# Graph layers of a 4096-node network: products with the first weights made from h directly and added on VectorE, in place of stored halves of h accumulated in PSUM

**Profiler page.** The page is one execution under the profiler, slowest core; times in us unless marked ns, Lnnn a source line. Parts: engine busy times, 40 slices in busy tenths (PEclk is TensorE's granted clock), DMA queues, the critical chain, the costliest instruction groups (busy, mean ns, idle before and its releaser), DMA issues.

```text
span 1186.2 us, 14885 instructions
## 1 busy us (share of the span) xinstructions
PE 1159.5 (98%) x5349; PEld 966.2 (81%) x5349; DVE 992.7 (84%) x925; ACT 625.5 (53%) x828; POOL 59.8 (5%) x112
## 2 busy tenths in 40 slices
PE   4999999999999999999999999999899999999997
PEld 4888888888888888888888888887788888888886
DVE  7977878778887788888988888887998989889986
ACT  6555556555565553354454544544466666565331
POOL 1000000000000000000000000000000000000000
PEclk9999999999999999999999999999999999999999
DMA  9768888888898868898998999999899999998631
GB/s 355 255 243 311 310 312 314 313 318 298 308 325 310 314 228 301 309 320 302 317 336 301 315 336 313 320 298 368 316 381 359 364 379 360 351 393 300 220 133 62
DMA packets 102552, 363.83 MB, mean 307 GB/s; under 512 B 11280, under 2 KB 11856, under 8 KB 102480
## 3 DMA queue, kind: packets, MB, share of 16 engines
q1 hardware_dynamic: 88832, 314.09, 73.5%
q0 software_dynamic: 13648, 48.80, 11.8%
HBM read 305.14 MB, written 57.70 MB: 306 GB/s over the span
## 4 chain that ended last, share of the span: by engine, by line
PE 92%; DVE 4%; DMA 1%; issue 1%; ACT 1%; SPq 0%; DVEq 0%
PE main L1094 30%; PE main L1095 29%; PE main L1096 29%; PE made L1096 1%; PE made L1094 1%; PE made L1095 1%; DVE lo L755 1%; DVE lo_last L755 1%; DMA raw<-adj_t 1%; DVE stats L763 1%; PE made L1164 1%; DMA x_all<-x_rows 1%; ACT x_all L572 0%; PE turned L1111 0%; DVE acc L819 0%
## 5 line engine op out<-in xcount | busy, mean ns | idle before, releaser
L1096 PE MATMUL main<-lo,g_hi 128*128 128x512 f32 x1280 | 498.7, 390 | 0.0
L1094 PE MATMUL main<-hi,g_hi 128*128 128x512 f32 x1200 | 469.8, 392 | 1.2 <-DVE lo_last L755 1.2
L1095 PE MATMUL main<-hi,g_lo 128*128 128x512 f32 x1200 | 467.0, 389 | 0.0
L755 DVE TENSOR_TENSOR lo<-raw,hi 128x1024 fp32r<-128x1024 f32 x256 | 312.8, 1222 | 125.3 <-PE main L1096 121.8
L673 ACT ACTIVATE hi<-raw 128x1024 fp32r<-128x1024 f32 x256 | 270.3, 1059 | 278.6 <-PE main L1096 219.8
L1096 PEld LDWEIGHTS main<-lo,g_hi 128*128 128x128 f32 x1280 | 240.6, 188 | 50.6
L1094 PEld LDWEIGHTS main<-hi,g_hi 128*128 128x128 f32 x1200 | 225.3, 188 | 49.2 <-issue 2.5
L1095 PEld LDWEIGHTS main<-hi,g_lo 128*128 128x128 f32 x1200 | 225.4, 188 | 45.1
L819 DVE SCALAR_TENSOR_TENSOR acc<-raw,acc 128x1024 f32<-128x1024 f32 x120 | 146.0, 1217 | 0.7
L1094 PE MATMUL main<-hi_last,g_hi 128*128 128x512 f32 x336 | 131.8, 392 | 6.1 <-DVE lo_last L755 4.0
L1095 PE MATMUL main<-hi_last,g_lo 128*128 128x512 f32 x336 | 131.3, 391 | 0.0
(11 more groups left out here) (144 smaller groups left out, 1106.6 us busy)
## 6 DMA issues: line engine op xcount, KB each, us to landing
raw<-adj_t SPq DMA_DIRECT2D x280, 512.0 KB, 5.9
rows_late<-adj_rows SPq DMA_DIRECT2D x64, 512.0 KB, 8.0
inc_mem<-made SPq DMA_DIRECT2D x46, 512.0 KB, 6.6
h_old<-h_mem POOLq DMA_DIRECT2D x32, 512.0 KB, 6.9
nat<-adj_rows SPq DMA_DIRECT2D x32, 512.0 KB, 5.5
xblk<-adj_rows SPq DMA_DIRECT2D x32, 512.0 KB, 5.7
raw_first<-inc_mem SPq DMA_DIRECT2D x22, 512.0 KB, 6.1
raw_first<-adj_t SPq DMA_DIRECT2D x22, 512.0 KB, 6.0
```

The source lines that it names most:

```text
L755: return nc.vector.tensor_tensor(dest, value, high.bitcast(f32), ALU.subtract)
L1094: nc.tensor.matmul(dest, stationary[HI], moving[HI], start=start, stop=False)
L1095: nc.tensor.matmul(dest, stationary[LO], moving[HI], start=False, stop=False)
L1096: return nc.tensor.matmul(dest, stationary[HI], moving[LO], start=False, stop=stop)
```

**Timings so far.**

- time, median of 3 runs: 1189.45 us (1188.73 to 1190.9)
- the profiled execution's own time: 1187.97 us
- its span: 1186.2 us
- TensorE matmul busy: 1159.5 us (98%)
- TensorE weight load busy: 966.2 us (81%)
- VectorE busy: 992.7 us (84%)
- ScalarE busy: 625.5 us (53%)
- GpSimd busy: 59.8 us (5%)
- mean DMA rate: 307 GB/s
- granted TensorE clock: 0.998 of full speed
- chain that ended last: TensorE 92%, VectorE 4%, DMA 1%, ScalarE 1%, issue 1%

**Computes.**

```python
def gc_layer(x, adj, W):
    return concatenate([x, adj @ x], axis=1) @ W

h = maximum(layernorm(x), 0)
h = relu(gc_layer(h, adj, W1))
h = relu(gc_layer(h, adj, W2))
x = x + h
h = maximum(layernorm(x), 0)
head = (adj > 0) / maximum(sqrt(sum((adj > 0) ** 2, axis=-1)), 1e-12)
inc = adj + head
x = x + (inc @ h) / sum(inc, axis=-1)
```

**Modification.** The products with the first weights are no longer accumulated in `main` with the chunks. In the head, `h @ W1a` of block b-1 is made behind the transposes of block b into `main[:, 1]`, which group 0 does not use; ScalarE copies it into the room of `x_all` of that block. `times_wb` uses one buffer (`made`) in place of two. In the first layer, `h_new @ W2a` is made at chunk 5 into `turned`, copied by ScalarE at chunk 8 and stored to DRAM (`y_mem`). VectorE adds the copy to the group's result at `TAKE` and in `take_x`. In the first layer the relu on ScalarE reads that sum, and the low half of h is made at chunk 2. The stores and loads of the halves of h (`h_mem`) are gone. The last block's x and degrees get a place of their own, and the block before it is finished at the last pair of chunks in place of the fifth; the first pairs of the last product have other buffers in another order.

```diff
-TAKE, MAKE, SPLIT_MADE_HI, SPLIT_MADE = 1, 3, 6, 7
+TAKE, SPLIT_TAKEN, MAKE, SPLIT_MADE_HI, SPLIT_MADE = 1, 2, 3, 6, 7
+MAKE_Y, LEAVE_Y = 5, 8
...
@@ sync
-            for b in range(NB):
-                store_head(b)
-                for c in head_chunks(b - 1):
-                    if c + RING < NC:
-                        load(c + RING)
-            for n in range((NB - 1) * HEAD_CHUNKS + RING, NC):
+            for n in range(RING, NC):
                 load(n)
...
@@ gpsimd
-            def load_h(q, k):
...
-            def store_h(q):
...
+            def store_y(q):
+                pool.wait_ge(y_ready, NB + q)
+                pool.dma_start(y_mem[q - 1, :, :], y_old[:, :, :].rearrange("p k n -> p (k n)")
+                               ).then_inc(y_stored, 16)
+
+            def load_y(b):
+                pool.wait_ge(y_stored, 16 * NB)
+                if b:
+                    pool.wait_ge(xblk_ready, b)
+                pool.dma_start(y_old[:, :, :].rearrange("p k n -> p (k n)"), y_mem[b, :, :]).then_inc(y_loaded, 16)
...
@@ scalar
+            def head_y(b):
+                if b < 0:
+                    return
+                act.wait_ge(y_done, b + 1)
+                nc.scalar.activation(y_first(b), main[:, 1, :, :], ACT.Copy).then_inc(y_ready, 1)
...
                 if c == TAKE:
-                    act.wait_ge(chunk_done, q * NC)
+                    act.wait_ge(z_ready, q)
                     if q > 1:
-                        act.wait_ge(h_stored, (q - 1) * 16)
                         act.wait_ge(made_done, q + (NB - 1))
-                    nc.scalar.activation(h_new[:, HI, :, :], main[:, half, :, :], ACT.Relu).then_inc(h_hi_ready, 1)
+                        act.wait_ge(y_done, q + (NB - 1))
+                    nc.scalar.activation(h_new[:, HI, :, :], y_first(b), ACT.Relu).then_inc(h_hi_ready, 1)
+                if c == LEAVE_Y:
+                    act.wait_ge(y_done, NB + q)
+                    if q > 1:
+                        act.wait_ge(y_stored, 16 * (q - 1))
+                    nc.scalar.activation(y_old[:, :, :], turned[:, :, :], ACT.Copy).then_inc(y_ready, 1)
...
@@ vector
                 if c == TAKE:
+                    dve.wait_ge(chunk_done, q * NC)
+                    dve.wait_ge(y_ready, q)
+                    nc.vector.tensor_tensor(y_first(b), main[:, half, :, :], y_first(b), ALU.add).then_inc(z_ready, 1)
+                if c == SPLIT_TAKEN:
                     dve.wait_ge(h_hi_ready, q + NB)
-                    lo_of(h_new[:, LO, :, :], main[:, half, :, :], h_new[:, HI, :, :],
-                          relu=True).then_inc(h_lo_ready, 1)
+                    lo_of(h_new[:, LO, :, :], y_first(b), h_new[:, HI, :, :], relu=True).then_inc(h_lo_ready, 1)
...
             def take_x(q):
+                b = q - NB - 1
                 dve.wait_ge(chunk_done, q * NC)
+                dve.wait_ge(y_loaded, 16 * (b + 1))
+                nc.vector.tensor_tensor(y_old[:, :, :], main[:, b % 2, :, :], y_old[:, :, :], ALU.add
+                                        ).then_inc(z_ready, 1)
+                dve.wait_ge(z_ready, q)
                 dve.wait_ge(xblk_loaded, (q - NB) * 16)
-                nc.vector.scalar_tensor_tensor(out=xblk[:, :, :], in0=main[:, (q - 1) % 2, :, :], scalar=0.0,
+                nc.vector.scalar_tensor_tensor(out=xblk[:, :, :], in0=y_old[:, :, :], scalar=0.0,
                                                in1=xblk[:, :, :], op0=ALU.max, op1=ALU.add).then_inc(xblk_ready, 1)
...
-                if b and j == FINISH:
+                if j == (NP - 1 if b == NB - 1 else FINISH) and b:
                     after_hyper(2 * NB + b)
...
@@ tensor
             def head_times(b):
                 pe.wait_ge(h_lo_ready, b + 1)
-                if b >= 2:
-                    pe.wait_ge(g_lo_ready, b - 1)
-                times_wb(made_of[b % 2], [head_part(part, b).rearrange("p (k n) -> p k n", k=K)
-                                          for part in (HI, LO)])
...
+                if b == 0:
+                    pe.wait_ge(w_lo_ready, 1)
+                else:
+                    pe.wait_ge(g_lo_ready, b)
+                times_wb(made, head_h(b))
...
+            def head_times_wa(b):
+                if b < 0:
+                    return
+                if b == 0:
+                    pe.wait_ge(w_lo_ready, 2)
+                else:
+                    pe.wait_ge(y_ready, b)
+                times_wa(main[:, 1, :, :], head_h(b), WA_1)
+
+            def times_wa(dest, h, place):
                 for f in range(K):
-                    weight = [m[:, k, f * P:(f + 1) * P] for m in w_of[place]]
-                    ins = three(main[:, q % 2, f, :], weight, [h_old[:, s, :] for s in (HI, LO)], False, False)
-                ins.then_inc(h_used, 1)
+                    for k in range(K):
+                        ins = three(dest[:, f, :], [m[:, k, f * P:(f + 1) * P] for m in w_of[place]],
+                                    [part[:, k, :] for part in h], k == 0, k == K - 1)
+                ins.then_inc(y_done, 1)
...
+                if c == MAKE_Y:
+                    pe.wait_ge(cols_taken, q)
+                    if q == 1:
+                        pe.wait_ge(y_ready, NB)
+                    times_wa(turned, [h_new[:, s, :, :] for s in (HI, LO)], WA_2)
...
-                if c in WA_AT:
-                    times_wa(q, WA_AT.index(c))
...
             for b in range(NB):
                 head_turn(b)
+                head_times_wa(b - 1)
                 head_products(b - 2)
-                if b == 0:
-                    pe.wait_ge(w_lo_ready, 1)
                 head_times(b)
+            head_times_wa(NB - 1)
```

More of the change, by code:

```diff
@@ L36 @@
 PLACES = 4
-WA_AT = (4, 9)
-TAKE, MAKE, SPLIT_MADE_HI, SPLIT_MADE = 1, 3, 6, 7
+TAKE, SPLIT_TAKEN, MAKE, SPLIT_MADE_HI, SPLIT_MADE = 1, 2, 3, 6, 7
+MAKE_Y, LEAVE_Y = 5, 8
 TURN, SUM, MEAN, SQUARE, VAR, ROOT, RSTD, NORM, SPLIT_NORM = 2, 5, 6, 8, 9, 10, 11, 12, 14
@@ L70, in late_at, with gnn_kernel @@
     return 5 + (45 * j) // PIECES
-def gnn_kernel(nc, adj_t, adj_rows, x_rows, x_cols, w, out, h_mem, x1_mem, rn_mem, rd_mem, inc_mem):
+def gnn_kernel(nc, adj_t, adj_rows, x_rows, x_cols, w, out, y_mem, x1_mem, rn_mem, rd_mem, inc_mem):
     f32, f32r = mybir.dt.float32, mybir.dt.float32r
@@ L108, in gnn_kernel @@
             w_2 = sb("w_2", [P, 2, K, D], f32r, graph_only)
-            h_old = sb("h_old", [P, 2, BW], f32r, graph_only)
+            y_old = sb("y_old", [P, K, BW], f32, graph_only)
         with ExitStack() as made_only:
             made_1 = sb("made_1", [P, CW], f32, made_only)
+            sb("made_rest", [P, CW], f32, made_only)
             made_2 = sb("made_2", [P, CW], f32, made_only)
@@ L157, in gnn_kernel @@
         made_place = [acc[:, :], made_1[:, :], made_2[:, :], made_3[:, :]]
-        rd_row = acc[:, 0:BW]
+        rd_row, rd_last = acc[:, 0:BW], acc[:, BW:CW]
+        x_last = made_3[:, :].rearrange("p (k n) -> p k n", k=K)
         rn_first = nat[:, :, :].rearrange("p t d -> p (t d)")[:, 0:BW]
@@ L185, in gnn_kernel @@
         h_lo_ready = sem("h_lo_ready")
-        h_stored = sem("h_stored")
-        h_loaded = sem("h_loaded")
-        h_used = sem("h_used")
+        y_done = sem("y_done")
+        y_ready = sem("y_ready")
+        y_stored = sem("y_stored")
+        y_loaded = sem("y_loaded")
+        z_ready = sem("z_ready")
         turned_done = sem("turned_done")
-        head_stored = [sem(f"head_stored{s}") for s in range(HEAD_RING)]
         made_done = sem("made_done")
@@ L223, in gnn_kernel @@
         rd_loaded = sem("rd_loaded")
+        last_loaded = sem("last_loaded")
         product = sem("product")
@@ L245, in head_part, with y_first @@
             return h_head[:, part, b % HEAD_RING, :]
+        def y_first(b):
+            return x_all[:, b, :, :].rearrange("p t d -> p (t d)").rearrange("p (k n) -> p k n", k=K)
         def tiles(b):
@@ L274, in pair_at @@
         def pair_at(i):
-            return (raw_first[:, 2:4, :], raw_first[:, 0:2, :], raw[:, 1:3, :], raw[:, 3:5, :],
+            return (raw_first[:, 0:2, :], raw[:, 1:3, :], raw[:, 3:5, :], raw_first[:, 2:4, :],
                     raw_last[:, 0:2, :], raw_last[:, 2:4, :])[i % PAIR_RING]
@@ L359, in load_pair @@
                 if i == 0:
[L360 to L365, removed]
+                    sp.wait_ge(made_stored[1], 16 * place_uses(1))
+                elif i in (1, 2):
+                    sp.wait_ge(lo_ready, 2 * CHUNKS - RING + 2 * i)
+                elif i == 3:
+                    sp.wait_ge(made_stored[2], 16 * place_uses(2))
+                    sp.wait_ge(xblk_ready, NB)
                 elif i < PAIR_RING:
@@ L426, in _ @@
                 sp.wait_ge(xblk_ready, 2 * NB + k)
-                sp.dma_start(out[NB - 1, :, k * BW:(k + 1) * BW], xblk[:, k, :]).then_inc(last_stored, 16)
+                sp.dma_start(out[NB - 1, :, k * BW:(k + 1) * BW], x_last[:, k, :]).then_inc(last_stored, 16)
```

(102 more changed lines are left out.)

**Outcome.** The edit cost 2.5% of the run time.

The changed kernel takes 1220.63 us (median of 4 executions, 1219.15 to 1221.36) against 1190.18 us for the kernel before (1188.73 to 1191.04): a ratio of 1.0249, 95% interval 1.0233 to 1.0265. It is slower by 30.4 us. The profiled executions took 1221.36 and 1187.97 us; their spans differ by 33.4 us.

What follows compares the result with a forecast made beforehand. The prediction took TensorE, busy 98% of the span, to set the end. It summed waits closing and opening as 1189.5 - 6 + 20, less something for queues running further ahead: 1201 us, range 1190 to 1209.

Steps and rivals of the forecast that it cites:

- TensorE sets the end, and its work is unchanged: Whole kernel: TensorE, busy 98% of the span, sets the end; the products with the first weights only move.
- The head gains 5 us, by the second and third waits there: Head: moved products in 2.7 us batches fill TensorE's second and third waits, worth about 5 us; the first wait stays.
- In the first layer the relu waits for the sum: First-layer group ends: relu waits for VectorE's sum; TensorE stalls 1.8 us at chunk 2, 0.4 at chunk 3; about 15 us.
- In the second layer 0.6 us in each of eight groups, 5 us: Second-layer group ends: VectorE's 1.2 us addition goes ahead of chunk 2's low half, costing 0.6 us eight times, about 5.
- Sum, less something for queues that run further ahead than reckoned: Whole kernel: 1189.5 - 6 + 20, less an unsized allowance because slack is tenths of a microsecond, giving 1201 us.
- The end gains 1 us: Kernel's end: the later finish of the last-but-one block may save 1 us more.
- The other side, no stall opens and 1184 us: Group boundaries: engines enter early enough for chunks 2 and 3, leaving only the head's gain, 1184 us; faster given 0.15.

**Why the direction was right and the size wrong.**

The kernel became 30.4 us slower because the products with the first weights, which TensorE had accumulated in `main` itself, are now added by VectorE, and because these additions and their buffer made queues that run in program order stand still. TensorE's list of matmuls did not change (5349 in both); its waits did. Three causes make up the loss:

- In the first layer ScalarE's relu waits for VectorE's sum, and the high half of the next chunk stood behind the relu. With the relu one place later alone the kernel took 1203.7 us in place of 1220.6.
- The last product takes its chunks in pairs. The load of pair 3 goes into the room of `y_old` and came late, and VectorE's step for pair 3 stands in its queue ahead of the low half of pair 1, for which TensorE waits. With that order changed alone it took 1213.2 us.
- In the second layer the addition itself delays the low half of chunk 2. With it left out it took 1213.5 us.

With the first two mended it took 1195.0 us, still above the 1190.2 of the kernel before; with the addition of the second layer left out as well, 1187.2 us.

The prediction said 1201 us, range 1190 to 1209. Below it is judged point by point. A lag is how much later than in the kernel before the groups start, in the profiled execution of each (spans of 1219.6 and 1186.2 us), with the moved products taken out.

- **TensorE sets the end, and its work is unchanged.** Right. Its waits grew by 22.1 us (22.7 to 44.8 us in all); the rest of the 33.4 us between the spans is the slower pace of products after waits, and a little in each group.
- **The head gains 5 us, by the second and third waits there.** Only the second is in the head (2.81 us at 22.92); the head's lag is -3.1 us. The third, 2.06 us for a low half, stands at 851.13 in the last product. A row of the waits list has no time in it, and the prediction gave it a place without looking at one; the changed kernel still has it (2.09 us at 886.84).
- **In the first layer the relu waits for the sum, with a row sum and chunk 2's high half behind it: 1.8 us at chunk 2, 0.4 at chunk 3, 1.3 where there is no row sum, about 15 us.** At chunk 2 the mechanism was right to the instruction: waits of 1.86 us where a row sum stands in the queue (five of eight), 0.83 in the two others of groups 1 to 7, 1.61 in group 8. At chunk 3 no wait came. Moving the relu one place removed all eight, with VectorE's load unchanged. The waits are 12.6 us, a little less than the sum had; the lag is 20.2 us, and the 7.6 us beside the waits were not in the sum. Of these, 2.8 us are two groups whose products ran at half clock for a while (below), and 2.4 us stayed in the kernel with the relu moved, where no wait was left.
- **In the second layer 0.6 us in each of eight groups, 5 us.** Waits of 0.52 to 1.11 us in seven groups, 5.0 us in all; the lag is 7.4 us, as each group also loses about 0.3 us beside the wait. The addition left out took that lag to 0.7 us and the time down by 7.2 us, of which about 1.5 is a shorter wait at the start of the last product.
- **Sum, less something for queues that run further ahead than reckoned.** The allowance was 2.5 us, and the waits of the two layers came to 17.6 us for the 20 summed. But the lag that comes beside a wait, 7.6 and 2.4 us, outweighed it, so for the time it had the wrong sign.
- **What the sum left out, the step that failed.** The sum has no term for the buffers of the first pairs, whose new order the change brought. The room of `y_old`, read until the last block is taken, is part of the room of pair 3, so its load was issued at 851.12, after `take_x`, where the one before was issued 8 us ahead of it. VectorE's queue has the step of pair 3 ahead of the low half of pair 1, and a late load that idles VectorE for 7.42 us became 10.28 us of TensorE's wait, in place of 1.78. The start of the last product lags 11.1 us by it and by the smaller waits and the half clock behind it, the largest miss of the sum. Without it the time would have been about 1209.5 us (1220.6 less 11.1, an estimate), at the very edge of the range; the under-counted lag of the two layers makes up most of the rest. With the order changed the wait was 0.56 us, with one of 3.76 us at pair 3 in its place; with the second layer's addition left out, an earlier release of the load brought it from 8.79 to 3.28 us.
- **The end gains 1 us.** 2.4: the block before the last is finished at the last pair, and the wait of 2.26 us at 1165.64 is gone.
- **The other side, no stall opens and 1184 us.** It did not come: before, the low half of chunk 2 ended at 199.87 and the products on it started at 200.13, a slack of 0.26 us, and an addition of 1.2 us went in front.

The Trainium skill, page "Perfetto Trace Analysis", section "Optimization Strategy", says to look for the gaps on the engine that is being optimized, and for the semaphore and the instruction behind each. This case agrees, and the runs add to it: in the changed kernel the instruction that released TensorE was VectorE's in every one of these gaps, while what held it was once ScalarE's order, once a load, and once VectorE's own work. Only following the wait one engine further told them apart. The same page, section "Optimizing Scalar/DVE Operations", advises breaking up instructions where Scalar or Vector are not saturated but cause bubbles on other engines. VectorE is 83% busy here and ScalarE 52%, so the case is that of the sentence; no run here broke one up, and the order alone gave back 25.7 us.

**What to carry to other kernels.**

When a result that was accumulated in PSUM is added by another engine, write out the queue of each engine around the group's end, in order, with the start times of the trace: where there is slack the cost is less the addition's 1.2 us than what stands behind the instruction that now waits for it. When a buffer's last reader moves later, list every later tensor that lies in the same room and when its load is issued, and then what stands behind the first instruction that reads that load. And before a wait from a summed list goes into a sum, look up its time in the timeline.

**What the runs showed that was not expected.**

TensorE's granted clock fell after waits of under 2 us, and not after each. Two stretches of the changed kernel that begin with the same wait of 1.86 us (granted clock third from the end):

```profile
169.10:177.10 8.00, 6.14 (x23) 5.05 (x23) 7.47 (x7) 4.53 (x8) 0.00 (x0) 0.79 0.64 196
222.50:230.50 8.00, 6.05 (x29) 5.08 (x29) 7.49 (x7) 5.51 (x9) 0.00 (x0) 1.00 0.90 322
```

In the first, six of the products after the wait start 0.43 us apart instead of 0.23, and the group lags 1.4 us more than its like. Four of the kernels have five waits of 1.86 us each in the first layer: the clock fell after 9 of these 20, and after none of the waits of 0.5 to 1.78 us. The runs do not show what decides it. After the wait of 10.28 us twelve products ran so, and the clock granted from 863.0 to 868.5 was 0.50. In the kernel before the one such place, but for the very end, is the wait of 2.06 us that ends at 851.13. A granted clock of 0.50 is the level of 1.2 GHz, 1.00 that of 2.4; the 0.79 is a mean of both. The Trainium skill, page "TensorE: Matmul & The Clock Gate", section "What's actually happening", says that in three measured kernels the clock gate was at one of these two levels and never between. The trace agrees: the products start 0.43 or 0.227 us apart, with a value between only where the level changes (0.36 us at 854.25 in the kernel before) or just behind a wait.

The price is small beside the waits: 1.4 us for each of the two groups of the first layer, and about 2.4 us behind the wait of 10.28 us (an estimate, twelve products at 0.43 in place of 0.23 us).
